# A written-out start of the pipeline on five engines, with new loads and norms, in a gated delta-rule layer

### What does this kernel compute?

```python
x = L0_attn_x                                   # (16, 256, 128)
xn = _layernorm(x, axis=-1)
x = x + _L0_attn_ref(xn, ...) + _L0_ffn_ref(xn, ...)

# attention: norms xn again, adds its own residual
q, k, v = xn @ Wq.T, xn @ Wk.T, xn @ Wv.T       # by heads of 64
alpha, aR = sigmoid(xn @ Wa.T + ba), sigmoid(xn @ WaR.T + baR)
beta, gamma = sigmoid(xn @ Wb.T + bb), sigmoid(xn @ Wg.T + bg)
def step(S, R):                                 # for each token
    kn = k_t / max(norm(k_t), 1e-12)
    r = clip(v_t - S.T kn, -1, 1)
    S = a_t * S;  S = S + b_t * kn (v_t - S.T kn)
    R = aR_t * R; R = R + g_t * kn (r - R.T kn)
    o = S.T q_t + R.T q_t
out = os @ Wo.T + residual

# FFN, 128 -> 512 -> 512 -> 512 -> 128
h = silu(x @ w1 * s1) * (x @ w2 * s2)
h = gelu(h @ h1 * s_h1); h = gelu(h @ h2 * s_h2)
return h @ w3 * s3
```

### What was edited?

The steps -3 to 0 of the loop are no longer executed by the loop: each engine gets a list of its own, call by call, and the loop starts at 1. In that list the projections of quad 0 come ahead of the FFN's first layer, and two of them go to banks of their own. The far half of quad 1 moves from GpSimd to VectorE, and GpSimd's operands against the state are split in two. All loads go on SyncE's queue: x, the identity, the scales, the weights of quad 0, other constants, and then the FFN's weights. Means and variances come from `bn_stats` and `bn_aggr`; the second norm's variance is worked out on the first one's, before the rows are normed. The second zeroing of a buffer has a semaphore of its own. Within the loop (steps 1 and on) the last FFN layers have slightly other places.

```diff
@@ SyncE
             sp.dma_start(v3(xa[:, :], NBLK), x.rearrange("(n p) m -> p n m", p=P)).then_inc(s["ld_x"], 16)
+            sp.dma_start(ident, consts[:, M_ID:M_ID + P]).then_inc(s["ld_ident"], 16)
+            sp.dma_start(cols[:, :], cols_in).then_inc(s["ld_cols"], 16)
...
+            load_weights(0)
+            sp.dma_start(cst[:, M_BD:], consts[:, M_BD:]).then_inc(s["ld_const"], 16)
+            sp.dma_start(wbg[:, :], wbg_in).then_inc(s["ld_bg"], 16)
...
             sp.dma_start(w1[:, :], w1T).then_inc(s["ld_up"], 16)
             sp.dma_start(w2[:, :], w2T).then_inc(s["ld_up"], 16)
-            load_weights(0)
...
-            for k in range(-3, LAST + 3):
+
+            load_weights(2)
+            blocks_out(0, 0)
+            keys_out(0)
+            blocks_out(0, 1)
+            keys_in(0)
+            lanes_in(0)
+            lanes_out(0)
...
+            for k in range(1, LAST + 3):
                 body(k)
@@ TensorE
+            project_a(0)
+            project_k(0)
+            project_r(0)
             first_layer(0)
-            for k in range(-3, LAST + 3):
+            norms(0)
+            project_q(0)
+            first_layer(1)
+            first_layer(2)
+            project_v(0)
+            beta_gamma()
+            first_layer(3)
+            project_q(1)
+            project_k(1)
+            project_a(1)
+            products(0, 0)
+            products(0, 1)
+            project_r(1)
+            products(0, 2)
+            norms(1)
+            products(0, 3)
+            project_v(1)
+            products(0, 4)
+            second_layer(0, 0)
+            products(0, 5)
+            second_layer(0, 1)
...
+            project_q(2)
+            second_layer(1, 1)
+            project_a(2)
+            project_k(2)
+            project_r(2)
+            second_layer(1, 2)
+            second_layer(1, 3)
+            products(1, 0)
...
+            project_v(2)
+            project_k(3)
+            level0_nx(0, 0)
+            project_q(3)
+            level0_nx(0, 1)
+            level0_zd(0, 0)
+            level0_zd(0, 1)
+            project_a(3)
+            level1_nx(0, 0)
+            level1_nx(0, 1)
+            project_r(3)
+            for k in range(1, LAST + 3):
                 body(k)
@@ VectorE
-                link(dve.tensor_reduce(mean, src, axis=AX.X, op=ALU.add))
-                link(dve.tensor_scalar(mean, mean, 1.0 / DM, None, ALU.mult))
-                link(dve.tensor_tensor(cen, src, bc(mean), ALU.subtract))
-                link(dve.tensor_tensor(tmp, cen, cen, ALU.mult))
-                link(dve.tensor_reduce(var, tmp, axis=AX.X, op=ALU.add))
...
+                for n in range(NBLK):
+                    ins = dve.bn_stats(st[:, 4 * NBLK + 6 * n:4 * NBLK + 6 * (n + 1)], xa[:, n * DM:(n + 1) * DM])
+                link(ins)
+                for n in range(NBLK):
+                    ins = dve.bn_aggr(st[:, 2 * n:2 * n + 2], st[:, 4 * NBLK + 6 * n:4 * NBLK + 6 * (n + 1)])
+                ins.then_inc(s["stat_ready"], 1)
...
+            mask_products(0, 3)
+            from_anchors(1)
+            far(dve, 1)
+            gate_clamp(3)
+            mask_products(0, 4)
+            scale_blocks(0, 0)
+            norm_k(1)
+            mask_products(0, 5)
+            scale_blocks(0, 1)
+            hidden(3)
+            own_half(1)
+            far_half(dve, 1)
...
@@ GpSimd
+            far(pool, 0)
+            state_keys(0)
+            state_rest(0)
+            far_half(pool, 0)
+            state_keys(1)
+            state_rest(1)
+            small_inverses(0)
+            far(pool, 2)
+            state_keys(2)
+            state_rest(2)
+            far_half(pool, 2)
+            small_inverses(1)
...
+            for k in range(1, LAST + 3):
                 body(k)
@@ ScalarE
             root(0)
+            root(1)
+            load_functions(LN_EXP_SET)
             keep_xn()
             act.wait_ge(s["ld_cols"], 16)
-            root(1)
             keep_xh()
             act.wait_ge(s["nba"], 1)
-            act.wait_ge(s["ready"], 1)
-            load_functions(LN_EXP_SET)
+
+            gate(0, 0)
+            squares(0)
+            gate_inverse(0)
+            gate(0, 1)
+            log_decay(0, 0)
+            log_decay(0, 1)
             gate_exp(0)
...
+            log_decay(2, 1)
+            gelu_layer()
+            norms(2)
+            from_begin(2)
+            to_anchor(2)
+            copy_v(2)
+            from_anchor(2)
+            level0(0)
+            copy_q(3)
...
```

More of the change, by code:

```diff
@@ L65 @@
 SEMAPHORES = {
-    "ld_const": "constants loaded", "ld_x": "x loaded", "ld_cols": "scales, norm's affine and the decays' biases loaded",
+    "ld_ident": "identity loaded", "ld_const": "other constants loaded", "ld_x": "x loaded", "ld_cols": "scales, norm's affine and the decays' biases loaded",
     "ld_up": "weights of FFN's first layer loaded", "ld_h1": "those of the second", "ld_h2": "those of the third", "ld_w3": "those of the last", "ld_s3": "their scales",
@@ L78 @@
     "acc_init": "acc starts as x + norm(x)",
-    "zeroed": "GpSimd's zeros", "ready": "buffers of attention hold their zeros",
+    "zeroed": "GpSimd's zeros", "ready": "buffers of attention hold their zeros", "last_zeroed": "so does the one over the norm's rows",
     "x_zeroed": "x_dram holds zeros",
@@ L257, in bgv, with far, far_half @@
             return t.rearrange("p (g b r c) -> p b c g r", g=QD, b=B, r=4)
+        def far(eng, n):
+            need(eng, "cum", 2 * n + 2)
+            need(eng, "e_k", n)
+            cm = v3(cum[:, :], NM)
+            anchor = cm[:, :, SUB + MID:SUB + MID + 1]
+            eng.tensor_tensor(v3(dk[:, 4 * T:6 * T], NM), cm[:, :, 0:SUB], anchor.to_broadcast([P, NM, SUB]), ALU.subtract)
+            eng.tensor_tensor(v3(dk[:, 6 * T:], NM), anchor, cm[:, :, C - 1:C], ALU.subtract).then_inc(s["dfar"], 1)
+        def far_half(eng, n):
+            need(eng, "e_k", n + 1)
+            need(eng, "kn", n + 1)
+            need(eng, "pr_ps", OPS * (n - 1))
+            need(eng, "kend", n - 1)
+            eng.tensor_tensor(v4(Kt[n % 2][:, :], 2, 8)[:, :, :, SUB:2 * SUB], v4(ek[:, 4 * T:6 * T], 2, 8),
+                              v3(kn[:, :], 8)[:, :, 0:SUB].unsqueeze(1).to_broadcast([P, 2, 8, SUB]), ALU.mult).then_inc(s["kfar"], 1)
         @block.sync
@@ L340, in body @@
             def body(k):
-                b, l = on(k + 2), on(k + 1)
-                if l:
-                    lanes_out(k + 1)
[L345 to L351, removed]
+                if k == LAST + 2:
+                    store(7)
+                if k == LAST + 1:
+                    store(6)
+                if on(k + 1):
+                    lanes_out(k + 1)
+                if k == LAST - 1:
+                    load_wo(6)
+                if k == 2:
+                    load_weights(3)
+                    load_wo(2)
+                if k == 4:
+                    load_wo(4)
+                if on(k + 2):
                     blocks_out(k + 2, 0)
@@ L370, in _ @@
             sp.dma_start(x_dram.rearrange("r e m a b -> (r e m) (a b)"), XF[:, :]).then_inc(s["x_zeroed"], 16)
-            for k in range(-3, LAST + 3):
+            load_weights(2)
[5 more added lines that the diff above has]
+            lanes_out(0)
+            blocks_out(1, 0)
+            blocks_out(1, 1)
+            lanes_in(1)
+            keys_out(1)
+            keys_out(2)
+            lanes_out(1)
+            blocks_out(2, 0)
+            keys_in(1)
+            blocks_out(2, 1)
+            lanes_in(2)
+            for k in range(1, LAST + 3):
                 body(k)
@@ L818, in _ @@
             turn(1, sq, PR1)
+            project_a(0)
+            project_k(0)
+            project_r(0)
             first_layer(0)
-            for k in range(-3, LAST + 3):
+            norms(0)
[19 more added lines that the diff above has]
+            second_layer(0, 1)
+            second_layer(0, 2)
+            second_layer(0, 3)
+            second_layer(1, 0)
+            project_q(2)
[6 more added lines that the diff above has]
+            products(1, 0)
+            products(1, 1)
+            products(1, 2)
+            norms(2)
+            products(1, 3)
+            products(1, 4)
+            products(1, 5)
+            project_v(2)
[10 more added lines that the diff above has]
+            for k in range(1, LAST + 3):
                 body(k)
@@ L1173, in body @@
-                if d:
+                if on(k):
                     s_clip(k, 1)
-                if e:
+                if on(k - 1):
                     add_out(k - 1)
@@ L1191, in body @@
                     operands_q(k + 3)
-                if d:
+                if on(k):
                     r_solved(k, 1)
                     s_state(k, 2)
+            clamp_s(0)
+            clamp_r(0)
+            running_sums(0, 0)
             gate_clamp(0)
-            add_bias()
+            running_sums(0, 1)
```

(207 more changed lines are left out.)

362 lines of the change are left out of this document (159 added, 203 removed).

### Where does the old version spend its time?

How to read it: one execution, slowest core, us unless ns; L and a number is a source line. 1 busy time by engine, 2 the same in 40 slices (tenths; PEclk the granted TensorE clock), 3 DMA queues, 4 the chain that set the end, 5 groups by cost and what they waited for, 6 DMA issues and landing times.

```text
span 353.3 us, 14338 instructions; the slowest of 8 cores (340.9 to 353.3 us)
## 1 busy us (share of the span) xinstructions
PE 298.4 (84%) x6184; PEld 238.4 (67%) x6184; DVE 233.4 (66%) x493; ACT 137.5 (39%) x279; POOL 159.4 (45%) x313
## 2 busy tenths in 40 slices
PE   0388569968598799999897979999999999998875
PEld 0254227537476678888795858888976877887765
DVE  1538666668463978699696847996984663445552
ACT  1267745458725243383353324543821301001000
POOL 9002702688847555555837661755657005300000
PEclk9999987989656989999998989999999999999989
DMA  6710000300440623135037632231440333230000
GB/s 164 247 62 0 2 2 2 76 28 2 77 133 2 147 67 75 32 49 134 7 58 167 138 113 39 57 97 28 68 137 2 62 79 75 44 80 4 4 17 17
DMA packets 46126, 22.92 MB, mean 65 GB/s; under 512 B 36208, under 2 KB 42992, under 8 KB 46064
## 3 DMA queue, kind: packets, MB, share of 16 engines
q1 hardware_dynamic: 45472, 21.70, 25.9%
q10 hardware_dynamic: 592, 0.30, 0.4%
HBM read 13.94 MB, written 8.06 MB: 62 GB/s over the span
## 4 chain that ended last, share of the span: by engine, by line
PE 65%; DVE 9%; POOL 8%; issue 6%; DMA 6%; ACT 4%; SPq 1%; ACTq 0%; DVEq 0%; POOLq 0%
PE bank L525 8%; PE bank L429 4%; PE bank L543 4%; PE bank L555 3%; POOL lane_t L1256 3%; POOL lane_x L1259 3%; PE bank L579 3%; PE bank L641 3%; PE bank L567 2%; PE bank L606 2%; PE bank L490 2%; PE bank L669 2%; PE bank L705 2%; PE bank L628 2%; DMA xa<-in_x 2%
## 5 line engine op out<-in xcount | busy, mean ns | idle before, releaser
L1256 POOL TENSOR_TENSOR lane_t<-lane_n,lane_x 128x15 f32<-128x15 f32 (+7 forms) x120 | 38.8, 324 | 48.3 <-DMA lane_n<-n_dram 39.4
L525 PE MATMUL bank<-kq,Kt 64*64 64x64 f32 (+1 forms) x1024 | 46.1, 239 | 1.1 <-DVE AS L995 1.1
L525 PEld LDWEIGHTS bank<-kq,Kt 64*64 64x64 f32 x1024 | 41.5, 141 | 7.7 <-issue 7.4
L1259 POOL TENSOR_TENSOR lane_x<-lane_x,lane_t 128x15 f32<-128x15 f32 (+7 forms) x120 | 38.1, 317 | 9.4
L1213 POOL TENSOR_TENSOR dk<-cum 128x512 f32<-128x512 f32 x8 | 8.6, 1079 | 55.8 <-DVE cum L936 55.8
L1447 ACT ACTIVATE oS<-bank 128x512 f32<-128x512 f32 x8 | 4.8, 598 | 52.1 <-PE bank L693 52.1
L1082 DVE TENSOR_TENSOR yS<-bank,betas 128x128 f32<-128x128 f32 x32 | 9.1, 285 | 23.1 <-PE bank L606 23.0
L995 DVE COPY_PREDICATED AS<-cst,bank 128x384 f32<-128x384 int32 x32 | 18.6, 584 | 8.3 <-PE bank L525 8.2
L1429 ACT ACTIVATE kend<-Kt,ek 128x64 f32<-128x64 f32 x96 | 23.7, 335 | 0.0
L936 DVE TENSOR_TENSOR_SCAN cum<-rst,dk 128x512 f32<-128x512 f32 x16 | 19.9, 1243 | 2.4 <-ACT dk L1378 2.4
L641 PE MATMUL bank<-yS,AS 64*64 64x64 f32 x256 | 17.0, 228 | 4.0 <-issue 2.5
(11 more groups left out here) (157 smaller groups left out, 799.5 us busy)
## 6 DMA issues: line engine op xcount, KB each, us to landing
k_dram<-kend SPq DMA_DIRECT2D x8, 384.0 KB, 2.7
kend_in<-k_dram SPq DMA_DIRECT2D x32, 96.0 KB, 2.6
wt<-in_win SPq DMA_DIRECT2D x4, 640.0 KB, 8.4
XF<-x_dram SPq DMA_DIRECT2D x32, 64.0 KB, 2.6
lane_n<-n_dram SPq DMA_DIRECT2D x16, 124.0 KB, 2.9
x_dram<-lane_x SPq DMA_DIRECT2D x16, 124.0 KB, 2.3
hw<-in_h1T SPq DMA_DIRECT2D x1, 1024.0 KB, 14.2
n_dram<-AS SPq DMA_DIRECT2D x32, 32.0 KB, 2.2
```

Of the source, the lines that this page charges most:

```text
L525: ins = pe.matmul(v3(dst[hd[h], o:o + kinds * C], kinds)[:, :, i * SUB:(i + 1) * SUB], Kt[n % 2][hd[h], m * 96 + i * SUB:m * 96 + i * SUB ...
L1256: pool.tensor_tensor(tv, lane_n[:, m * SUB + m + 1:m * SUB + BASE].unsqueeze(2).to_broadcast([L, rows, m + 1]), xv[:, m, 0:m + 1].unsqueez ...
L1259: pool.tensor_tensor(xv[:, m + 1:, 0:m + 1], xv[:, m + 1:, 0:m + 1], tv, ALU.subtract).then_inc(s["lane_step"], 1)
```

### What were the times without the change?

| what | value |
|---|---|
| time, median of 3 runs | 353.43 us (352.59 to 356.7) |
| time of the profiled execution | 355.12 us |
| its span on the slowest core (2) | 353.3 us, other cores 340.9 to 351.6 |
| PE busy | 298.4 us (84%) |
| VectorE (DVE) busy | 233.4 us (66%) |
| GpSimd (POOL) busy | 159.4 us (45%) |
| ScalarE (ACT) busy | 137.5 us (39%) |
| chain that ended last | PE 65%, DVE 9%, POOL 8%, issue 6%, DMA 6% |
| x lands (chain in order of time) | 7.35 us |

### What happened to the run time?

The edit saved 5.1% of the run time.

| what | before | after |
|---|---|---|
| time, median | 353.5 us (352.59 to 356.7, 4 runs) | 336.85 us (334.16 to 339.38, 4 runs) |
| ratio after to before, 95% interval | | 0.9488 [0.9393, 0.9584] |
| span of the slowest core in the profiled execution | 353.3 us | 332.4 us |
| PE busy | 298.4 us | 287.2 us |
| VectorE / GpSimd / ScalarE busy | 233.4 / 159.4 / 137.5 us | 233.9 / 154.9 / 136.8 us |

The kernel became faster by 16.65 us (353.5 - 336.85), about 5%. The engines do nearly the same work; TensorE's alone is 11.2 us less, at a mean granted clock on that core of 0.967 instead of 0.937.

The account below looks back on a forecast made before the run. The prediction took quad 0's chain through GpSimd to bound the ramp, and TensorE the later loop. Start (2.5 us), earlier products (13 us more) and the chain through the inverse (2 us there) summed to about 20: 353.4 - 20 = 333 us, range 321 to 345.

Parts of the forecast that it names:

- Statistics and fewer dependent passes start TensorE 2.5 us sooner: At the kernel's start, statistics for the norms and fewer dependent passes were to let TensorE begin 2.5 us sooner.
- Quad 0's products near 37 us: In the ramp, quad 0's masked products were to start near 37 instead of 52.79 us, counted as 13 us more.
- The substitution from 55 to 70 us and the first level-0 product at 76 us: Quad 0's GpSimd substitution was to run from near 55 to near 70 us, its first level-0 product near 76, against 94.78.
- The rest of the inverse gains 2 us from a fuller TensorE: After quad 0's first level-0 product, the rest of its inverse was to gain 2 us because TensorE is fuller.
- Nearly all of it reaches the end: From quad 2 on, order unchanged and TensorE-bound, so nearly all of about 20 us was to reach the kernel's end.

### Why was the prediction right, and where a step was not?

The forecast was 333 us (321 to 345); measured were 336.85 us. The direction and the path were right: quad 0's products come sooner, and what follows them with them. Of the sum, which put 20 us at the end of the ramp, 14.2 us were there: one term had the wrong sign, and the trips through DRAM were sized too short.

**The main cause.** The gain comes from quad 0's chain (projections, masked products, GpSimd's substitution, inverse): its products start 16.5 us sooner (51.3 to 34.8 us, median of the cores), and the last output copy comes 16.7 us sooner. The new order with the old loads and norms took 341.26 us, against 352.54 us for the kernel before on the same chip; the new loads and norms with the old order took 349.62 us. So about four fifths of the gain is the order (with two banks, the moved far half and the FFN's other places in it) and one fifth the start. That it is quad 0's place in the list, and not the amount of TensorE's work, was shown twice. With five repeats of a projection (about 4.3 us at full clock) ahead of quad 0's products the kernel took 341.97 us; with the same repeats behind them, beside GpSimd's substitution, 337.04 us. And with only quad 1's last gate and norms put ahead of quad 0's products again, the kernel took 343.06 us. The Trainium skill, TensorE: Matmul & The Clock Gate, section "Step-by-step: what each phase is for", says that matmuls stay in program order and only weight loads are pulled ahead; the trace agrees, as matmuls whose operands were ready stood behind one that waited 0.93 us for ScalarE.

**"Statistics and fewer dependent passes start TensorE 2.5 us sooner": right for the norms, but not the whole start.** TensorE's first transposes come 4.3 us sooner on core 2 (12.75 to 8.41 us), the second norm's 4.3 us sooner too (medians). The norms' part is as forecast: from x's landing to the second norm's transposes it is 8.3 us before and 5.8 after (medians of the eight cores). The forecast left out that x itself lands sooner, at 3.90 instead of 6.02 us. By itself, with the old order, the start was worth 2.9 us of time. Some of the early landing is slack: x lands between 3.50 and 4.46 us on the eight cores, and the second norm's transposes start at 9.73 to 9.77 on all of them; on core 3, where x lands first, VectorE stands 0.96 us within the norm, and the profile does not show for what.

**Quad 0's products near 37 us: right.** They start at 36.21 us on core 2, whose rows the forecast used.

**The substitution from 55 to 70 us and the first level-0 product at 76 us: late by 2 and 3.5 us.** On core 2 the copy that the forecast counted as the substitution's begin stands at 54.75 us, as forecast; but its first step runs at 57.31, its last ends at 71.7, and the product stands at 79.53 us. It was N's way through DRAM that ended the substitution's wait (1.71 us after GpSimd was ready), and the small inverses' way through DRAM took 7.8 us, where the forecast had left 6; in the kernel before it was 7.3 us from GpSimd's next step to the product (87.45 to 94.78). These DRAM trips were the chain's next links, and the forecast sized them too short.

**"The rest of the inverse gains 2 us from a fuller TensorE": wrong.** From the first level-0 to the last level-1 product it took 12.9 us before and 13.9 us after on core 2 (medians of the cores 12.9 and 14.1). TensorE was not fuller ahead of it: the other work had been done earlier, it stood idle for 5.15 us until the small inverses were back (4.22 us before, for a copy of v), and then ran at half clock, as before. The stretch is 1.0 us longer as one more projection stands in it (1.13 us at 92.41 us). Busy time by stage of the kernel after, core 2: stretch, length, PE, PEld, DVE, ACT, POOL (instructions), granted clock, DMA share, GB/s.

```profile
80.00:95.00 15.00, 13.88 (x264) 11.35 (x262) 8.75 (x11) 4.42 (x9) 6.01 (x16) 0.60 0.19 53
95.00:110.00 15.00, 11.46 (x276) 9.89 (x278) 13.59 (x27) 9.43 (x22) 9.90 (x19) 1.00 0.27 67
```

The mean granted clock is 0.60 of full speed in the first stretch, most of it at the lower of the two levels (1.2 and 2.4 GHz), and 1.00 in the second. With 4.3 us of useless matmuls in the pause the clock stayed at 1.00 on this core and the same stage took 10.2 us (medians of the cores 0 to 3: 13.9 us without and 11.6 with them). The Trainium skill, same page, section "What's actually happening", says that the slow clock is the default and activity releases it; the run with the pause filled agrees: the same projection took 1.13 us instead of 2.07 us.

**"Nearly all of it reaches the end": right.** The gain is 14.2 us at the last level-1 product and 16.7 us at the last output copy. So it reached the end, and 2.5 us more, which no term of the forecast had; that the time came within 4 us of the forecast is in part owed to them, and so to luck. The gain grew in the first loop step, where the granted clock from 110 to 140 us was 0.89 to 0.94 on the cores before and 0.94 to 1.00 after; that the clock is the reason was not tested.

**The far half moved to VectorE** was named among the means without a price. With it back on GpSimd the kernel took 339.03 us, with an interval that overlaps that of the change; quad 0's substitution then started 1.0 us later on one core and 0.9 us sooner on another. It is not a main part; whether it is worth 2 us or nothing stays open.

### What carries over to other kernels?

In a pipeline's ramp, find the chain that lets the first item into the slowest serial stage (here 14 us of substitution on GpSimd and two trips through DRAM), and put every step of it ahead of all other work on each in-order engine: a step whose operands are ready must not stand behind one that still waits. Fillers belong behind the hand-over to that stage: 4.3 us of extra matmuls there did not delay the chain, and ahead of it they cost 5 us. When work is moved out of a pause, look at what the engine does at its end: TensorE's clock was at half after a pause of 5 us, and filling it made the next stage 2 to 4 us shorter. Here that brought no time (337.04 against 336.85 us): on two of four cores TensorE waited again one stage later and fell to the lower clock there (0.60 of full speed on core 2).

### What did the runs show of the hardware that had not been expected?

x landed later and less evenly with the old start, though its load was the first issue on its queue in both: at 4.52 to 7.68 us over the cores before, and at 3.50 to 4.46 us after. With the new order and the old start the median was 5.86 us, with the old order and the new start 3.90 us, so it belongs to the loads' arrangement; whether the second issuing queue or the bigger loads next behind x do it was not tried. The Trainium skill, DMA: Bandwidth & Descriptors, section "Issuing engines are not separate DMA queues", says that transfers issued by several engines run on the same 16 DMA engines and interleave, which fits.

The same pair of VectorE multiplications took 1.28 us for quad 0 and 3.09 us for quad 1, where GpSimd was multiplying operands of its own (51.13 to 54.75 us). With GpSimd idle it took 1.29 us in later quads too (at 117.35 and 146.72 us), and beside the short steps of a substitution 1.39 to 1.50 us. The timeline of VectorE after:

```profile
33.73 1.28 DVE L1070 TENSOR_TENSOR Kt<-ek,kn 128x512 f32<-128x512 f32 x2
...
50.85 3.09 DVE L1070 TENSOR_TENSOR Kt<-ek,kn 128x512 f32<-128x512 f32 x2
```

The Trainium skill, SBUF — State Buffer, section "SBUF: two separate sides", says that the two engines' shared port pair goes to one of them at a time, for VectorE's operations with two SBUF inputs among others; the trace agrees in direction, with 1.81 us on this pair.
